# Two graph layers on eight cores: no transposes of the identity ahead of the first projection, and epsilon added by VectorE in the first group

**Profiler page.** How to read it: one execution, slowest core, us unless ns; L and a number is a source line. 1 busy time by engine, 2 the same in 40 slices (tenths; PEclk the granted TensorE clock), 3 DMA queues, 4 the chain that set the end, 5 groups by cost and what they waited for, 6 DMA issues and landing times.

```text
span 341.7 us, 5308 instructions; the slowest of 8 cores (339.2 to 341.7 us)
## 1 busy us (share of the span) xinstructions
PE 329.8 (97%) x1902; PEld 306.1 (90%) x1902; DVE 266.6 (78%) x563; ACT 174.8 (51%) x354; POOL 197.8 (58%) x242
## 2 busy tenths in 40 slices
PE   6999989999999999999999999999999999999991
PEld 6889879989989989989988988999999989999990
DVE  4876597747574876783777798889999999999787
ACT  1632661735528536526554577547553922834552
POOL 3114435420770595661879552432989999699991
PEclk9999999999999999999999999999999999999996
DMA  6985091020291000028300228311057010053222
GB/s 156 247 188 164 8 244 56 3 61 2 62 159 52 1 0 2 0 94 247 130 0 1 71 70 213 89 69 33 1 174 227 1 33 0 2 182 97 94 92 93
DMA packets 27338, 29.19 MB, mean 85 GB/s; under 512 B 1328, under 2 KB 27056, under 8 KB 27312
## 3 DMA queue, kind: packets, MB, share of 16 engines
q1 hardware_dynamic: 27168, 28.65, 30.3%
q10 hardware_dynamic: 144, 0.20, 0.2%
HBM read 23.34 MB, written 5.51 MB: 84 GB/s over the span
## 4 chain that ended last, share of the span: by engine, by line
PE 57%; DVE 18%; POOL 11%; DMA 7%; issue 3%; ACT 2%; SPq 0%; POOLq 0%; DVEq 0%; ACTq 0%
PE pq L378 9%; PE pq L380 8%; PE pq L379 8%; PE pp L378 8%; PE pp L380 8%; PE pp L379 8%; DMA xin<-in_x 4%; DMA ht<-in_l_w_lin_t 3%; DVE l_stats L1566 3%; PE pp L369 3%; POOL l_val_lo L1901 2%; DVE l_val L1580 1%; POOL l_zc L1948 1%; POOL l_zc L1946 1%; PE l_pq L1298 1%
## 5 line engine op out<-in xcount | busy, mean ns | idle before, releaser
L971 POOL TENSOR_TENSOR val_lo<-val,val_hi 128x384 fp32r<-128x384 f32 x31 | 30.2, 982 | 42.0 <-ACT val_hi L492 41.6
L684 DVE TENSOR_TENSOR pt_lo<-pp,pt_hi 128x512 fp32r<-128x512 f32 x48 | 32.4, 683 | 26.4 <-ACT pt_hi L485 26.3
L485 ACT CAST pt_hi<-pp 128x512 fp32r<-128x512 f32 x48 | 28.0, 586 | 46.8 <-PE pp L380 46.7
L1298 PE MATMUL l_pq<-kept_w_hi,ht_split 128*128 128x384 f32 x144 | 49.2, 342 | 0.1
L1299 PE MATMUL l_pq<-kept_w_lo,ht_split 128*128 128x384 f32 x144 | 48.5, 337 | 0.0
L1300 PE MATMUL l_pq<-kept_w_hi,ht_split 128*128 128x384 f32 x144 | 48.5, 336 | 0.0
L1901 POOL TENSOR_TENSOR l_val_lo<-l_val,l_val_hi 128x384 fp32r<-128x384 f32 x24 | 28.2, 1200 | 9.3 <-ACT l_val_hi L1393 9.3
L492 ACT CAST val_hi<-val 128x384 fp32r<-128x384 f32 x32 | 16.1, 514 | 32.1 <-DVE val L697 31.8
L1298 PEld LDWEIGHTS l_pq<-kept_w_hi,ht_split 128*128 128x128 f32 x144 | 27.1, 188 | 0.9 <-DVE l_val L1580 0.5
L1299 PEld LDWEIGHTS l_pq<-kept_w_lo,ht_split 128*128 128x128 f32 x144 | 27.1, 188 | 0.0
L1300 PEld LDWEIGHTS l_pq<-kept_w_hi,ht_split 128*128 128x128 f32 x144 | 27.1, 188 | 0.0
(11 more groups left out here) (257 smaller groups left out, 1055.4 us busy)
## 6 DMA issues: line engine op xcount, KB each, us to landing
xres<-in_x SPq DMA_DIRECT2D x4, 768.0 KB, 6.9
xin<-x_scratch SPq DMA_DIRECT2D x4, 768.0 KB, 7.7
xin<-in_x SPq DMA_DIRECT2D x3, 768.0 KB, 9.4
x_scratch<-xres SPq DMA_DIRECT2D x3, 768.0 KB, 4.0
adj_tr<-in_adj_t SPq DMA_DIRECT2D x8, 256.0 KB, 5.1
adj_n<-in_adj SPq DMA_DIRECT2D x8, 256.0 KB, 6.5
l_xres<-x_scratch SPq DMA_DIRECT2D x2, 768.0 KB, 8.6
out<-l_xres SPq DMA_DIRECT2D x2, 768.0 KB, 4.3
```

The lines of the kernel that those rows point to most:

```text
L485: act.copy(pt_hi[:, m, w, :], bank[:]).then_inc(pt_hi_ready[s], 1)
L684: dve.tensor_tensor(pt_lo[:, m, w, :], bank[:], pt_hi[:, m, w, :].bitcast(F32), ALU.subtract).then_inc(empty, 1)
L971: pool.tensor_tensor(val_lo[:, i, 0:H], val[:, i, :], val_hi[:, i, 0:H].bitcast(F32), ALU.subtract).then_inc(val_lo_ready[s], 1)
L1298: pe.matmul(out_ap, l_hi, r_hi, start=(first and n == 0), stop=False)
```

**Old kernel.**

| what | before |
|---|---|
| time, median of 3 (lowest to highest) | 342.67 us (342.28 to 343.38) |
| profiled execution, its own time | 343.42 us |
| span of its slowest core | 341.7 us (cores 339.2 to 341.7) |
| PE busy | 329.8 us (97%), 1902 matmuls |
| VectorE busy | 266.6 us (78%) |
| GpSimd busy | 197.8 us (58%) |
| ScalarE busy | 174.8 us (51%) |
| chain that ended last | PE 57%, DVE 18%, POOL 11%, DMA 7%, issue 3%, ACT 2% |

**Reference program.**

```python
h = relu(layernorm(x))                      # (x - mean) / sqrt(var + 1e-5)
for l in range(2):                          # L0
    m_left, m_right = h @ W_left[l].T, h @ W_right[l].T
    u = where(j >= i, h @ m_left.T, h @ m_right.T) / sqrt(384)
    e = exp(u) * adj
    ctx = (e / (e.sum(2) + 1e-10)) @ (h @ W_lin[l].T + b_lin[l])
    h = relu((ctx - mean) / (std + 1e-3) * ln_a[l] + ln_b[l])
x = x + h
h = relu(layernorm(x))                      # then L1: one round of attention over the
x = x + L1(h, adj)                          # same graphs, with three value projections
```

**Patch.** The two counts of transposes of the identity become zero, so TensorE's first instruction is the transpose of the first centred graph. In the first group alone, VectorE adds epsilon to the variance behind its own moments, and GpSimd does the power only; the semaphore steps follow. The other groups keep GpSimd's addition.

```diff
-WARM_UP = 32
-WARM_BETWEEN = (6, 3, 3, 6)
+WARM_UP = 0
+WARM_BETWEEN = (0, 0, 0, 0)
...
-                dve.wait_ge(bn_ready[n], norms(n, g))
+                dve.wait_ge(bn_ready[n], norms(n, g) + (G if n == 2 else 0))
...
-                dve.wait_ge(bn_ready[2], i + 1)
-                dve.bn_aggr(mv[2][:, i, :], stats[2][:, i, :]).then_inc(mv_ready[2], 1)
+                dve.wait_ge(bn_ready[2], 2 * i + 1)
+                dve.bn_aggr(mv[2][:, i, :], stats[2][:, i, :]).then_inc(bn_ready[2], 1)
+
+                dve.wait_ge(bn_ready[2], 2 * i + 2)
+                dve.tensor_scalar(inv[2][:, 0, i:i + 1], mv[2][:, i, 1:2], LN_EPS, None, ALU.add).then_inc(mv_ready[2], 1)
...
-            def front_inverse(g, graphs=slice(0, G), nth=None):
-
-                nth = norms(2, g) if nth is None else nth
-                pool.wait_ge(mv_ready[2], nth)
-                pool.tensor_tensor(inv[2][:, 0, graphs], mv[2][:, graphs, 1], num[:, N_LN_EPS, graphs], ALU.add).then_inc(inv_step[2], 1)
-                pool.wait_ge(inv_step[2], nth)
-                pool.tensor_tensor(inv[2][:, 3, graphs], inv[2][:, 0, graphs], num[:, RSQRT, graphs], ALU.pow).then_inc(inv_ready[2], 1)
+            def first_inverse(i):
+                one = slice(i, i + 1)
+
+                pool.wait_ge(mv_ready[2], i + 1)
+                pool.tensor_tensor(inv[2][:, 3, one], inv[2][:, 0, one], num[:, RSQRT, one], ALU.pow).then_inc(inv_ready[2], 1)
+
+            def front_inverse(g):
+
+                pool.wait_ge(mv_ready[2], norms(2, g))
+                pool.tensor_tensor(inv[2][:, 0, :], mv[2][:, :, 1], num[:, N_LN_EPS, :], ALU.add).then_inc(inv_step[2], 1)
+                pool.wait_ge(inv_step[2], g)
+                pool.tensor_tensor(inv[2][:, 3, :], inv[2][:, 0, :], num[:, RSQRT, :], ALU.pow).then_inc(inv_ready[2], 1)
...
             for i in range(G):
-                front_inverse(0, slice(i, i + 1), i + 1)
+                first_inverse(i)
```

**Outcome.** The edit hardly moved the run time (+0.40%).

The kernel took 342.22 us before and 343.85 us after (medians of runs side by side), a ratio of 1.0040 with a 95% interval of 1.0026 to 1.0053.

A forecast was written before the change was run, and what follows sets the result against it. The prediction took the start to be bounded by the load of x, not by TensorE. Its terms summed as 2.1 + 0.3 - 1.0 = +1.4 us, giving 344.1 us, range 342.6 to 345.5 us.

The forecast's parts named there:

- No time freed on the path: Start of the kernel: the transposes of the identity fill idle time, so taking them out frees no time on the path.
- A slow spell of the projection worth 2.1 us: First projection: 3.4 us at half pace loses 1.7 us, up to 5 us loses 2.5 us; taken as 2.1 us.
- A start 0.3 us later by slow transposes: Before the first projection: the last graph's three transposes at 215 instead of 111 ns each add 0.3 us.
- Epsilon put at 0: Ahead of the first graph's centring: saves GpSimd an addition, adds a small operation to VectorE's queue; put at 0.
- 1.0 us swallowed by a wait at 46 us: At 46.41 us: TensorE's 1.00 us idle on VectorE, behind late weights, stays and absorbs 1.0 us of delay.
- The strongest way to no slowdown: Real graphs' transposes restore pace by some 13 us; 0.6 us lost, swallowed at 46 us: 342.7 us; within 0.3%: 0.32.

**Why the prediction was right in its sum, and wrong in several of its terms.**

The main cause is the removal of the transposes of the identity, through the pace that was forecast. Without them TensorE starts on real work cold, that is, at about half its pace: the first matmuls of the first projection stood 0.43 us apart in place of 0.233 us, 2 to 9 of them by core, and the projection took 13.5 to 14.9 us on the eight cores where it had taken 12.7 us. With all transposes put back and epsilon left on VectorE, the projection took 12.8 us and the kernel the time of before (ratio 0.9995, 0.9981 to 1.0009). Epsilon's new place adds to it: without the transposes it starts the projection up to 0.43 us later. How the time divides between the two is not settled. In one comparison the transposes taken out alone gave a ratio of 1.0010 (0.9998 to 1.0022), which is not clear of no change, and the whole change 1.0023 (1.0012 to 1.0035). The forecast was 344.1 us, 1.4 us more than the 342.67 us known then; measured were 343.85 us beside 342.22 us, 1.63 us more.

The Trainium skill, in "TensorE: Matmul & The Clock Gate" (section "What's actually happening"), puts it so: "the default state is throttled, and activity releases the throttle." Its section "Wait — 56ns, not 53.3ns?" has matmuls of 512 columns 426.7 ns apart in the cold state; the trace agrees, with 0.43 us.

- **No time freed on the path: not quite.** The forecast had the transposes of the identity end before the projection needs TensorE. With epsilon on VectorE and the 32 ahead of the first graph in place, the projection began 0.26 us earlier without the 18 between the graphs (4.85 in place of 5.11 us behind the start of the third graph's statistics, a mark that waits for the load). In the whole change this gain was eaten up: from the span's start the projection began at 11.3 to 12.2 us, before at 11.0 to 11.9 us.
- **A slow spell of the projection worth 2.1 us: the mechanism was right, the size too large on most cores.** On the four cores where nothing else slowed TensorE the projection grew by 1.0 to 1.6 us; on the slowest core it grew by 2.2 us, of which about 1.75 us are the nine slow matmuls. When the change was run again, it grew by 0.4 to 1.9 us. No run shows a spell of one length, 3.4 to 5 us, moving onto the projection, as the forecast had it: by the recorded changes of clock the slow part reached 0.9 to 4.1 us into it, by core and execution. Part of the slow spell is spent on the transposes of the real graphs (0.88 us for the first three, before 0.55 us), and a slow matmul costs 0.19 us (0.43 less 0.233), not a full second 0.233 us.
- **A start 0.3 us later by slow transposes: near.** From the kernel with the 32 ahead of the first graph to the one without any, both with epsilon on VectorE, the start went from 4.85 to 5.25 us behind the third graph's statistics, by 0.40 us.
- **Epsilon put at 0: wrong by up to 0.43 us.** The addition stands in VectorE's queue once for each graph, and two of them lie between the third graph's load and the centring of the second graph. Behind that same mark the projection began at 4.82 us with the transposes taken out alone and at 5.25 us with the whole change; where the fourth graph's load was late, the difference was 0.21 us. With all 50 transposes in place it was 0.33 us (4.78 and 5.11 us), which the whole time did not show (ratio 0.9995). Beside each other the whole change took 0.43 us more than the removal alone (343.73 and 343.30 us), as much as the delay, but the intervals of the two ratios overlap.
- **1.0 us swallowed by a wait at 46 us: misread as a property of the kernel.** The forecast let this wait for late weights stay. It was read from the page's core, the slowest of its execution, and the seven others had none; after the change no core had it. The delay of these cores passed on: cores 4 to 6, which had neither that wait nor a lowered clock, began their last matmul 0.8 to 1.3 us later, the median core 1.4 us later, and the last core only 0.6 us later. The wait still bears on the metric, since in three of the four executions profiled with such a wait a core held there was the slowest. That would explain why projections 0.4 to 1.9 us longer made the whole only 0.6 us slower when the change was run again, but no run shows it.
- **Left out: a dip.** In the profiled execution of the change the granted clock fell to 0.81 from about 22.5 to 30 us on the four cores of die 0, which cost each 0.7 us. In all seven executions timed with the result the mean granted clock of those cores was 0.988 to 0.993, and 0.992 to 0.997 on the others. When the change was run again no core dipped there and the ratio was 1.0023 (1.0012 to 1.0035) in place of 1.0040 (1.0026 to 1.0053). The 0.0017 between them is 0.6 us, about the dip's price, but the intervals overlap and the two comparisons need not have been on one chip, so that share is suggested and not shown.

So the total came out near because terms offset each other: the slow spell was taken too large on most cores, while epsilon and the dip were put at nothing and a delay was counted as swallowed that on most cores was not. That the sum missed by only 0.2 us is in part luck. The strongest way to no slowdown, a pace already regained at about 13 us, did happen on some cores (two slow matmuls on cores 2 and 3), but each of the eight cores regains it at its own time, and the slowest counts.

What stays open is what calls the dip. It was missing from the first 32 us of every kernel profiled afterwards, with and without the transposes, so the removal by itself does not bring it on. Those ran on chips 2 and 15; on which chip the dip was seen is not known, so the chip itself remains a candidate.

**What to carry to other kernels.**

Work that fills TensorE while it waits for the first load costs nothing that the time shows (ratio 0.9995 with epsilon moved and all 50 transposes, or the 32 ahead alone, in place), and buys the full pace for the real work on most cores; placed between pieces of real work in the cold state it is paid like the work itself (ratio 1.0048 with only the transposes between the graphs). A wait on the page's core is no slack of the kernel until the other cores show it too. Count a delay from an event that waits for a load: from the fourth graph's statistics epsilon seemed to cost 0.21 us, from the third's it was 0.43 us, since epsilon had delayed the fourth's too. Read the pace from the distance of starts, since here matmuls 0.43 us apart ran under a granted clock of 1.00 at the head of a trace.

**What the runs showed of the hardware that was not expected.**

- The granted clock read 1.00 from 13 to 15 us with matmuls 0.43 us apart, as long as no change of clock had been recorded on that core. Where the pace had been gained and lost before, the column showed 0.50 at the same distance.
- The pace can be lost with little idle time: with only the 32 transposes ahead, core 3 stood still for 2.19 us, ran three transposes, stood still for 0.71 us, and was at 0.50 from 11.2 us on. Core 6 stood still for 0.89 and 0.86 us and fell at 11.5 us; core 4 stood still for 1.19 and 0.71 us and kept the pace, and so did the five others.
- From about 22.5 to 30 us the granted clock was 0.81 on the four cores of die 0, in the profiled execution of the change; the other die stayed at 1.00 under the same work, and on die 0 the clock was back at 1.00 by 31 us with TensorE still full. The Trainium skill's page "TensorE: Matmul & The Clock Gate" (section "Seeing it yourself") tells of a current limit that takes a whole die to 13/16 of the clock once three of its cores run dense matmuls, and holds it while the load lasts. The trace agrees in the figure (0.81) and in the die, but not in the rest.
- At 0.81 the projection's matmuls stretched by 13% (0.263 over 0.233 us), not by the 23% that 1 / 0.81 would give.
